# Routed SwiGLU and int8 layer: 16 sorted token tiles run as 19 masked tile-expert pairs, with the element-wise work spread anew

**Profiler page.** The page is one execution under the profiler, slowest core; times in us unless marked ns, Lnnn a source line. Parts: engine busy times, 40 slices in busy tenths (PEclk is TensorE's granted clock), DMA queues, the critical chain, the costliest instruction groups (busy, mean ns, idle before and its releaser), DMA issues.

```text
span 196.3 us, 3424 instructions
## 1 busy us (share of the span) xinstructions
PE 155.2 (79%) x854; PEld 84.8 (43%) x864; DVE 152.6 (78%) x387; ACT 119.0 (61%) x241; POOL 108.6 (55%) x144
## 2 busy tenths in 40 slices
PE   0080397799989999999999999999999999995400
PEld 0080394344455554545545545535445455442200
DVE  2923799787999797798897897977988987887930
ACT  2479998556486856766666667577666646437200
POOL 4007677851323366656665674665566556665780
PEclk9996579999999999999999999999999999999995
DMA  3896698752000010110001101101101011100030
GB/s 44 324 390 205 148 324 298 209 165 39 3 0 0 3 45 3 50 40 17 1 0 57 53 0 53 53 0 55 53 1 55 3 53 53 53 3 37 17 118 0
DMA packets 6285, 14.86 MB, mean 76 GB/s; under 512 B 1343, under 2 KB 1343, under 8 KB 6272
## 3 DMA queue, kind: packets, MB, share of 16 engines
q0 software_dynamic: 3040, 9.18, 14.1%
q1 hardware_dynamic: 2944, 5.51, 8.5%
q10 hardware_dynamic: 288, 0.00, 0.1%
HBM read 10.49 MB, written 4.98 MB: 79 GB/s over the span
## 4 chain that ended last, share of the span: by engine, by line
PE 35%; DVE 33%; issue 12%; ACT 9%; DMA 6%; POOL 2%; DVEq 1%; SPq 0%; POOLq 0%; ACTq 0%
DVE xn L720 9%; PE ps_acc L555 7%; DVE x L687 6%; PE ps_xT L486 5%; ACT ahi L435 5%; PE ps_aT L486 4%; DMA ctx_sb<-in_ctx_dram 4%; DVE wt L763 4%; PE ps_y L513 3%; PE ps_y L512 3%; PE ps_y L511 3%; DVE small L855 2%; PE ps_h L511 2%; DMA xg<-in_x_dram,gather_row 2%; DVE small L848 2%
## 5 line engine op out<-in xcount | busy, mean ns | idle before, releaser
L511 PE MATMUL ps_h<-wt,xhi 128*128 x76 | 28.8, 379 | 1.4 <-DVE wt L763 1.1
L411 ACT ACTIVATE xc<-x,small 128x512 f32<-128x512 f32 x19 | 13.7, 722 | 26.0 <-DVE small L691 26.0
L512 PE MATMUL ps_h<-wt,xlo 128*128 x76 | 28.8, 379 | 0.0
L513 PE MATMUL ps_h<-wt,xhi 128*128 x76 | 28.8, 379 | 0.0
L280 POOL TENSOR_TENSOR small<-small,half 128x1 f32<-128x1 f32 x19 | 10.7, 563 | 32.1 <-DVE small L702 32.1
L261 POOL DMA_INDIRECT xg<-in_x_dram,gather_row x19 | 18.7, 985 | 17.1 <-DVE no_token L677 12.2
L511 PE MATMUL ps_y<-wt,ahi 128*128 x72 | 27.3, 379 | 0.0
L512 PE MATMUL ps_y<-wt,alo 128*128 x72 | 27.3, 379 | 0.0
L513 PE MATMUL ps_y<-wt,ahi 128*128 x72 | 27.3, 379 | 0.0
L268 POOL TENSOR_TENSOR small<-small,half 128x1 f32<-128x1 f32 x19 | 10.7, 564 | 26.0 <-DVE small L713 26.0
L289 POOL TENSOR_TENSOR x1b<-x,bias_row 128x512 f32<-128x512 f32 x19 | 24.1, 1267 | 1.3 <-DVE o L870 1.0
(11 more groups left out here) (150 smaller groups left out, 332.8 us busy)
## 6 DMA issues: line engine op xcount, KB each, us to landing
ctx_sb<-in_ctx_dram SPq DMA_DIRECT2D x3, 1024.0 KB, 10.3
ctx_sb<-in_ctx_dram SPq DMA_DIRECT2D x2, 512.0 KB, 12.8
ffn_sb<-in_L_ffn_weight_dram SPq DMA_DIRECT2D x1, 1024.0 KB, 6.2
xg<-in_x_dram,gather_row POOLq DMA_INDIRECT x19, 3.9
bias_in<-in_L_ffn_bias_dram SPq DMA_DIRECT2D x1, 256.0 KB, 7.7
out_dram<-o,row_now POOLq DMA_INDIRECT x16, 2.8
out_dram<-yt,scatter_row POOLq DMA_INDIRECT x2, 2.2
gates<-in_g_xattn_dram ACTq DMA_DIRECT2D x1, 0.5 KB, 2.7
```

Of the source, the lines that this page charges most:

```text
L511: pe.matmul(bank_out[:, :], lhs_hi, w_hi, start=(c == 0), stop=False)
L512: pe.matmul(bank_out[:, :], lhs_lo, w_hi, start=False, stop=False)
L513: mm = pe.matmul(bank_out[:, :], lhs_hi, w_lo, start=False, stop=(c == K - 1))
```

**Starting point.**

| what | value |
|---|---|
| median of 3 runs | 198.67 us (198.24 to 198.89) |
| span of the profiled execution | 196.3 us |
| PE busy | 155.2 us (79%) |
| DVE busy | 152.6 us (78%) |
| ACT busy | 119.0 us (61%) |
| POOL busy | 108.6 us (55%) |
| turns of x on PE (L486 ps_xT), 19 tiles | 12.8 us |
| int8 products on PE (L555), 19 tiles | 17.6 us |
| norm of x on DVE (L720), 19 tiles | 20.7 us |

**Reference program.**

```python
x = x + tanh(g_xattn) * routed_swiglu(layernorm(x), ids, ctx, ctx, ctx)
x = x + tanh(g_ffn) * int8_linear(layernorm(x), weight, bias)

# routed_swiglu, for the tokens of expert e
g = silu(h @ Wg[e].T); u = h @ Wu[e].T; y = (g * u) @ Wd[e].T
# int8_linear
w_q = round(weight / w_scale)          # scale per output row
x_q = round(x / x_scale)               # scale per token
y = (x_q @ w_q.T) * x_scale * w_scale + bias
```

**Patch.**

- The 16 tiles are now full: tokens are sorted and packed with no padding. A tile that holds tokens of two experts is run once for each, and J = 16 + 4 - 1 = 19 pairs (tile, expert) are run. The result of a pair is multiplied by a mask (`y_coef`) and added to the tile's x in place. Gather, first norm, turn and split of x, second norm, rounding, int8 product, sum and scatter run once per tile, 16 times.
- Each expert has its own weight scale, from the sum of squares of its weights (one matmul with ones over the lanes). Units are of 1024 columns, 8 of them: 4 for experts 0 and 1 are turned ahead of the pipeline, 4 inside steps 0 and 1; units 3 to 7 share one pair of PSUM banks. The first product waits for 2 units.
- Both norms' statistics are `bn_stats`/`bn_aggr` on VectorE, in place of sums and squares on ScalarE. The norm of x and the rounding move from VectorE to GpSimd, as do the rounding and the diagonal scaling of the int8 weight. All sums are on GpSimd.
- The routing has fewer steps, its slots' product comes ahead of the weight turns on TensorE, and no tile count per expert is rounded up.
- Tanh comes after the squares on ScalarE. The loop is unrolled fully (23 steps).

```diff
-    NT = N // P + E - 1
+    T = N // P
+    J = T + E - 1
-        UNIT_BANKS = [bank[n] for n in ("u0", "u1", "aT", "y", "h", "acc")]
+        ps_h, ps_u, ps_ya, ps_x, ps_q = bank("h", 2), bank("u", 2), bank("ya", 2), bank("x"), bank("q")
+        ps_y, ps_acc = ps_ya[:, 0:D], ps_ya[:, D:2 * D]
+        UNIT_BANKS = [ps_u, ps_h, ps_ya, ps_u, ps_u, ps_u, ps_u, ps_u]
...
 gpsimd
+            for s in range(STEPS):
+                if s + 2 < T:
+                    x_rstd(s + 2)
+                    x_norm(s + 2)
+                if s + 7 < T:
+                    gather(s + 7)
+                if 0 <= s - 5 < T:
+                    x1_rstd(s - 5)
+                    biased(s - 5)
+                if 0 <= s - 8 < T:
+                    scatter(s - 8)
+                if 0 <= s - 5 < T:
+                    rounded(s - 5)
+                if s == 5:
+                    ffn_scaled()
+                if 0 <= s - 7 < T:
+                    summed(s - 7)
...
 scalar
+            square(0)
+            square(1)
+            unit_high(0)
+            unit_high(1)
+            square(2)
+            x_high(0)
+            unit_high(2)
+            square(3)
+            unit_high(3)
+            square(4)
+            act.wait_ge(gates_in, 32)
+            act.activation(gates[:, 2:4], gates[:, 0:2], ACT.Tanh).then_inc(tanh_done, 1)
+            for s in range(STEPS):
+                if s + 1 < T:
+                    x_high(s + 1)
+                if 0 <= s - 5 < T:
+                    x1_centre(s - 5)
+                if 0 <= s - 6 < T:
+                    quantized(s - 6)
+                if s < J:
+                    silu(s)
+                if s < 2:
+                    unit_high(4 + 2 * s)
+                    unit_high(5 + 2 * s)
+                if s < J:
+                    a_high(s)
...
 tensor
+            for s in range(STEPS):
+                if 0 <= s - 7 < T:
+                    int8_product(s - 7)
+                if 0 <= s - 6 < T:
+                    turn_rounded(s - 6)
+                if s + 1 < T:
+                    turn_x(s + 1)
+                if s < J:
+                    e0[s] = first_product(s)
+                if s < 2:
+                    unit(4 + 2 * s)
+                    unit(5 + 2 * s)
+                if s == 6:
+                    ffn_weight_turned()
+                if 0 <= s - 1 < J:
+                    second_product(s - 1, e0[s - 1])
+                if s < J:
+                    turn_a(s)
...
 vector
+            def first_residual(j):
+                dve.wait_ge(R["y"], j + 1)
+                if j == 0:
+                    dve.wait_ge(scales, Y_COEF)
+                    row = xg[:, 0, :]
+                else:
+                    t = dve.value_load(pair_ti[0:1, j:j + 1], min_val=0, max_val=T - 1)
+                    row = xg[:, bass.ds(t, 1), :].rearrange("p a d -> p (a d)")
+                after(dve, R["x1"], j)
+                dve.scalar_tensor_tensor(out=row, in0=ps_y, scalar=y_coef[:, j:j + 1], in1=row,
+                                         op0=ALU.mult, op1=ALU.add).then_inc(R["x1"], 1)
+            for s in range(STEPS):
+                if 0 <= s - 5 < T:
+                    x1_stats(s - 5)
+                if s + 2 < T:
+                    x_stats(s + 2)
+                if s == 0:
+                    norm(3)
+                    pair_scales()
+                if s + 1 < T:
+                    x_low(s + 1)
+                if 0 <= s - 5 < T:
+                    x1_amax(s - 5)
+                if s < J:
+                    gated(s)
+                if 0 <= s - 7 < T:
+                    second_scaled(s - 7)
+                if s < 2:
+                    unit_low(4 + 2 * s)
+                    unit_low(5 + 2 * s)
+                if s == 4:
+                    ffn_steps()
+                if 0 <= s - 1 < J:
+                    first_residual(s - 1)
+                if s < J:
+                    a_low(s)
```

More of the change, by code:

```diff
@@ L113, in routed_swiglu_and_int8_ffn @@
[L113 to L123, removed]
-        UNIT_BANKS = [bank[n] for n in ("u0", "u1", "aT", "y", "h", "acc")]
+        xg = sb("xg", [P, T, D], f32)
@@ new lines, in routed_swiglu_and_int8_ffn @@
+        rtot = sb("rtot", [P, T], f32)
+        xs = sb("xs", [P, T], f32)
+        xn = [sb(f"xn{b}", [P, D], f32) for b in range(2)]
+        sil = [sb(f"sil{b}", [P, D], f32) for b in range(2)]
+        ahi = [sb(f"ahi{b}", [P, D], f16) for b in range(2)]
+        alo = [sb(f"alo{b}", [P, D], f16) for b in range(2)]
+        xc = [sb(f"xc{b}", [P, D], f32) for b in range(2)]
+        t_ = [sb(f"t{b}", [P, D], f32) for b in range(2)]
+        q_ = [sb(f"q{b}", [P, D], bf16) for b in range(2)]
@@ new lines, in routed_swiglu_and_int8_ffn, with bank @@
+        yt = [sb(f"yt{b}", [P, D], f32) for b in range(2)]
+        x1b = [sb(f"x1b{b}", [P, D], f32) for b in range(3)]
+        o_ = [sb(f"o{b}", [P, D], f32) for b in range(2)]
+        def bank(name, n=1):
+            return es.enter_context(nc.psum_tensor(f"ps_{name}", [P, n * D], f32))
+        ps_h, ps_u, ps_ya, ps_x, ps_q = bank("h", 2), bank("u", 2), bank("ya", 2), bank("x"), bank("q")
+        ps_y, ps_acc = ps_ya[:, 0:D], ps_ya[:, D:2 * D]
+        UNIT_BANKS = [ps_u, ps_h, ps_ya, ps_u, ps_u, ps_u, ps_u, ps_u]
@@ L132, in routed_swiglu_and_int8_ffn @@
+        dve_consts = sem("dve_consts")
         route = sem("route")
[L133 to L139, removed]
+        GE, GE_SUM, ONEHOT, SEEN, PLACE, PLACE_OWN, SLOT_F, SLOT, LANE, TILE_HOT, LANE_HOT, ROW_OF = range(1, 13)
@@ L154, in after @@
+        ffn_ready, step_ready, bias_ready = sem("ffn_ready"), sem("step_ready"), sem("bias_ready")
+        names = ("bn1 mv1 ve1 rs1 xn xT xhi xlo h silu a aT ahi alo y x1 bn2 mv2 ve2 rs2 xc amax m127 rtot "
+                 "t tT q acc xs yt x1b o")
+        R = {n: sem(f"{n}_done") for n in names.split()}
         def after(eng, s, n):
-            if not (isinstance(n, int) and n <= 0):
+            if n > 0:
                 eng.wait_ge(s, n)
-        EARLY = len(gathered_first)
-        LOOP0, LOOP1, LAST = 6, 14, NT + 5
@@ L161, in routed_swiglu_and_int8_ffn @@
[L161 to L210, removed]
@@ L219, in _, with rows @@
         def _(sp):
[L220 to L228, removed]
+            def rows(e):
+                return ctx[e, :, :].rearrange("(c p) j -> p c j", p=P)
+            sp.dma_start(ctx_sb[:, 0, 0:K // 2, :], rows(0)[:, 0:K // 2, :]).then_inc(ctx_in[0], 16)
+            sp.dma_start(ctx_sb[:, 0, K // 2:K, :], rows(0)[:, K // 2:K, :]).then_inc(ctx_in[E], 16)
+            for e in range(1, E):
+                sp.dma_start(ctx_sb[:, e, :, :], rows(e)).then_inc(ctx_in[e], 16)
+            sp.dma_start(gates[:, 0:1], g_xattn.rearrange("(a n) -> a n", a=1).to_broadcast([P, 1]))\
+              .then_inc(gates_in, 16)
+            sp.dma_start(gates[:, 1:2], g_ffn.rearrange("(a n) -> a n", a=1).to_broadcast([P, 1]))\
+              .then_inc(gates_in, 16)
+            sp.wait_ge(gathered[2], 16)
             sp.dma_start(ffn_sb[:, :, :], ffn_weight.rearrange("(c p) j -> p c j", p=P)).then_inc(ffn_in, 16)
@@ L332, in _, with biased @@
-            steps(gp, stages)
-            gp.wait_ge(scattered[0], 16 * ((NT + 1) // 2))
-            gp.wait_ge(scattered[1], 16 * (NT // 2))
+            x_rstd(0)
+            x_norm(0)
+            gather(3)
+            x_rstd(1)
+            x_norm(1)
+            for t in range(4, 7):
+                gather(t)
+            def biased(i):
+                if i == 0:
+                    gp.wait_ge(bias_ready, 1)
+                gp.wait_ge(R["x1"], i + E)
+                after(gp, R["o"], i - 2)
+                gp.tensor_tensor(x1b[i % 3][:, :], xg[:, i, :], bias_row[:, :], ALU.add).then_inc(R["x1b"], 1)
@@ new lines, in silu @@
+            def silu(j):
+                b = j % 2
+                act.wait_ge(R["h"], j + 1)
+                after(act, R["aT"], j - 1)
+                if j == 0:
+                    act.wait_ge(first_scaled, 2)
+                    by = first_bits[:, 0:1].bitcast(f32)
+                else:
+                    act.wait_ge(scales, INV_H)
+                    by = inv_h_bits[:, j:j + 1].bitcast(f32)
+                act.activation(sil[b][:, :], ps_h[:, b * D:(b + 1) * D], ACT.Silu, scale=by)\
+                   .then_inc(R["silu"], 1)
@@ new lines, in a_high, with x1_centre @@
+            def a_high(j):
+                b = j % 2
+                act.wait_ge(R["aT"], j + 1)
+                after(act, R["y"], j - 1)
+                act.activation(ahi[b][:, :], ps_h[:, b * D:(b + 1) * D], ACT.Copy).then_inc(R["ahi"], 1)
+            def x1_centre(i):
+                act.wait_ge(R["mv2"], i + 1)
+                after(act, R["t"], i - 1)
+                act.activation(xc[i % 2][:, :], xg[:, i, :], ACT.Identity, bias=mv2[:, i, 0:1], scale=-1.0)\
+                   .then_inc(R["xc"], 1)
@@ L392, in _ @@
[L392 to L413 removed]
```

(183 more changed lines are left out.)

868 lines of the change are left out of this document (355 added, 513 removed).

**After the run.** The edit cost 11.0% of the run time.

The changed kernel takes 220.63 us (219.41 to 221.6, 4 runs) against 198.78 us for the kernel before in the same comparison. The ratio is 1.110, with a 95% interval of 1.106 to 1.115: it is slower by 22 us. The span of the profiled execution is 218.3 us against 196.3.

A forecast was written before the change was run, and what follows sets the result against it. TensorE was taken to bound the middle; start near 50, five steps near 6.6 us plus 5, eight near 7.7, four near 7, last residual about 181, end about 14: span about 195, time 197.5 us, range 190 to 205.

The forecast's parts named there:

- steps 2 to 6: Five steps after the start, by TensorE's work: near 6.6 us each, with 5 us more for the int8 weight.
- steps 7 to 14: The eight full steps in the middle, by TensorE's work: near 7.7 us each.
- The rival: GpSimd's fixed order, rounding last: TensorE waits 0.5 us in each of nine full steps, 202 us; chance of slower 0.38.
- The step length: In the middle TensorE bounds the kernel, busy 19.15 of 20 us; one step takes 7.69 us.
- The int8 weight: Its preparation, counted within the five steps near 6.6 us: 5 us more.
- The start: First product near 26, gaining 6 us; half or more given back in steps 0 and 1; step 2 starts near 50.
- The tail: After the last residual: shrinks from 18 us to about 14, as the last tile starts its second norm earlier.
- The three tiles less: First and last steps: about 5 us less TensorE work, shortening these steps to about 6.6 to 7 us.

The follow-up runs named there:

- four edits: Kernel after the change plus rounding first on GpSimd, int8 weight two steps earlier, all weight units ahead of the pipeline, last three sums on VectorE: 202.67 us.

**Why the prediction was wrong.**

The prediction was 197.5 us, faster by 0.6%, in a range of 190 to 205, and the kernel took 220.63.

**The main cause, in one sentence.** GpSimd got the rounding of each tile late in its work of a step, behind a bias sum of 1.26 us and, from step 8 on, a scatter of 1.08 us, and TensorE, which turns that tile ahead of nearly all else of a step, waited for it; moving only that rounding forward in GpSimd's order took the time from 220.63 to 210.33 us, 10.3 us of the 22. Giving the rounding back to VectorE did the same (210.28 us).

**The step that failed.** The forecast let TensorE's own work set the length of every step and left waits for GpSimd out of the sum. Against its terms the span came out 23.3 us too long: the silu of step 2 came 2 us late, steps 2 to 6 took 44.7 us in place of 38, steps 7 to 14 took 67.2 in place of 61.6, from the silu of step 15 to the last residual it was 2.7 us more, and behind it 20.3 in place of 14. The largest part that one edit takes away is the wait for GpSimd: it alone takes 8.2 us off steps 7 to 14.

**The rival was the right mechanism, and mis-sized.** The prediction named just this order as its strongest way to the other side, with 0.5 us in each of nine steps and 202 us as the result. That is 4.5 us, where the order was worth 10.3. I had the durations right or too long (0.70 us for a rounding and 0.76 for a norm, against an estimate of 0.85). What I missed is that a wait brings others with it. In the long steps TensorE waited 2.3, 2.3, 1.0 and 1.0 us for the tile, and behind the last three of these stood 0.9 to 1.0 us of issue gap ahead of the first product. With the rounding moved forward the waits fell by 5.8 us and the issue gaps by 2.7, 8.5 us together, of the 9.3 that the steps from 2 to 18 got shorter. Behind the two longest waits the first product ran at the lower of TensorE's two clock levels, 1.2 GHz: the matmuls then followed each other every 0.43 us in place of 0.215 at 2.4 GHz. The stretch from 100 to 120 us has a mean granted clock of 0.91, and 1.00 with the rounding moved forward. The stretch from 80 to 100 us has 0.83 in both kernels, as the 3.1 us wait for the int8 weight stands in it too. (The whole run has 0.882 against 0.959 before, but that counts the start and the tail as well.)

The clock around the second of these waits, which ends at 114.05 (busy time by stretch; the granted clock is the third number from the end):

```profile
112.00:114.00 2.00, 0.00 (x0) 0.00 (x0) 1.93 (x5) 0.00 (x0) 1.77 (x4) 1.00 0.11 41
114.00:116.00 2.00, 0.97 (x9) 0.74 (x10) 0.94 (x5) 1.07 (x2) 1.89 (x3) 0.89 0.23 90
116.00:118.00 2.00, 2.00 (x6) 0.69 (x6) 1.17 (x4) 0.62 (x2) 2.00 (x3) 0.50 0.00 0
```

The first matmuls of the first product behind it, 0.40 to 0.43 us apart in their starts (start us, us, engine, line):

```profile
115.87 0.60 PE L515 MATMUL ps_h<-wt,xhi 128*128 x1 [0.98 <-issue]
...
116.27 0.63 PE L516 MATMUL ps_h<-wt,xlo 128*128 x1
...
116.69 0.63 PE L517 MATMUL ps_h<-wt,xhi 128*128 x1
...
117.12 0.63 PE L515 MATMUL ps_h<-wt,xhi 128*128 x1
```

The Trainium skill, in "TensorE: Matmul & The Clock Gate", section "HAM oscillation — how this bites in real kernels", describes this pattern for waits on a DMA: the engine is throttled in a wait and the next burst of matmuls starts cold. The trace agrees for the two waits of 2.3 us, with GpSimd in place of the DMA, though here the clock fell only behind the wait, after eight short turns and 0.98 us of idle in the rows above; ahead of the first of them TensorE had also waited 1.6 us for the gated value. Behind the two waits of 1.0 us the clock stayed at 1.00 (120 to 160 us).

**The step length: its cause was misread.** I took a step of 7.69 us as TensorE's own work, because TensorE was busy 19.15 us of 20. But the waits of the kernel before list 8.1 us, in 15 steps, in which TensorE stood still for the norm of x on VectorE, 0.54 us each. With that norm on GpSimd and the statistics in `bn_stats`, the undisturbed steps after take 7.1 to 7.2 us. This is a real gain of some 0.5 us per step that I had not counted: with the rounding moved forward, steps 9 to 18 ran at 7.21 us. Which of the two moves brings it was not run apart. In the kernel after, the long steps ate it up, and the mean of steps 9 to 18 is 7.69 us as before. That this is close to the step lengths of the forecast is luck: a gain and a loss that it both missed cancel there.

**The int8 weight: counted as 5 us of TensorE work, and it cost more.** From the silu of step 5 to that of step 7 the kernel takes 25.1 us, where before it takes 15.4 (there the weight is prepared in steps 0 to 4, the longest of which, step 3, takes 9.5 us). A maximum over all four rows at once holds VectorE for 2.28 us, GpSimd spends 4.1 us on the scaling and rounding, and the first int8 product waits 3.1 us for ScalarE's copy of the turned weight. With the preparation two steps earlier, and nothing else, the kernel took 215.50 us, 5.1 us less. With the rounding moved forward as well it was 207.99 us, 2.3 us less than with the rounding alone; between the silus of steps 2 and 18 the traces give 3.5 us (120.7 against 124.3). So 2.3 to 3.5 us are a cost of its own. Whether the rest is shared with the late rounding, or is the spread between starts, is open.

**The start: right in its shape, too early in one term.** I put the first product near 26 us; it came at 29.14. The x of the first tile was split by 24.8 us, but TensorE's order has the fourth expert's norm ahead of the first product, and that waits for ScalarE's last square until 27.7. Then the first product ran at half clock (granted clock 0.55 from 20 to 35 us). I had said that half or more of the early gain is given back in steps 0 and 1, and the start of step 2 near 50: its silu came at 55.93, where 50 means a silu near 54. I had taken the four units in one pair of banks for the cause. With all units ahead of the pipeline in three pairs the silu of step 2 came only 2.6 us earlier and the time was 219.62 us. The waits for the units were nearly gone (1.0 us in place of 5.4), but in step 0 TensorE then waited 3.1 us for the gated value, as VectorE had other work ahead of it. So most of the 8.7 us by which step 2 comes late is left unexplained. VectorE's order in step 0, the norms ahead of the first product and the half clock are candidates that the traces show; they were not tried.

**The tail: the wrong way.** I expected 14 us from the last residual to the end in place of 18. It took 218.3 - 197.97 = 20.3 us. After the last residual GpSimd still had four sums and four scatters to do, one behind the other. The last three of each in the chain of waits (start us, us, what):

```profile
204.21 1.24 POOL o L299
...
206.23 1.01 POOL out_dram L304
...
207.27 1.28 POOL o L299
...
209.34 0.99 POOL out_dram L304
...
210.35 1.29 POOL o L299
...
212.42 0.99 POOL out_dram L304
```

A sum of two tiles takes 1.27 us on GpSimd and 0.69 us on VectorE, where the kernel before did its last three (one of them took 1.26). With the last three sums on VectorE and the three other edits, the time from the silu of step 18 to the end was 26.7 us, against 29.8 in the kernel with the rounding forward and the int8 weight earlier alone; the weight units are long done by then. The int8 products of the last two tiles also ran longer, 1.86 and 1.89 us against 1.02 before, at a mean granted clock of 0.52 from 200 to 218 us; what that adds to the tail was not tried. The Trainium skill's "GPSIMD Engine Reference", section "4.1 Engine selection", says that GpSimd is about twice as slow for two-input operations and roughly at line rate for one-input ones; the trace agrees in the first half, with 1.27 against 0.69 us. For one input it shows a gap: the rounding took 0.70 us on GpSimd against 0.49 on VectorE before, 1.4 times as long.

**What held.** The three tiles less do shorten steps at both ends: the silus of steps 2 to 4 are 6.1 us apart (55.93, 61.98, 68.08), a little less than the 6.6 foretold. What is open: of the 22 us, 18 were taken back by four edits, and the last 4 have no tested cause. By the traces they lie in the start: in the kernel with four edits the silu of step 2 comes 6.4 us later than before (53.56 against 47.19), the steps from 2 to 18 take 2.8 us less (120.7 against 123.6), and from there to the end it is 1.1 us more (26.7 against 25.6).

**What to carry to other kernels.**

When work moves to an engine with room, ask not only how long it takes there but where in that engine's order it lands, and who waits for it first. An engine at 56% can hold up one at 74%, and the cheapest remedy is to put the item that the bottleneck needs next ahead of those that nobody waits for (here 10.3 us for moving one call).
Before calling a nearly full engine the bound, read its list of waits: 0.5 us per step was hidden in a share of 96%. And price a wait of TensorE at more than its length, as it can bring an issue gap and a stretch at half clock.
One-time preparations belong into steps in which the engines that do them are idle, not into the step in which a further stage begins.

**What the runs showed of the hardware.**

- The gap ahead of the first product, idle that the profile puts down to issue, is 0.0 to 0.4 us in steps in which TensorE had not waited, and 0.9 to 1.0 us behind three of the four long waits for the rounded tile. With the waits for the rounded tile gone it fell from 4.2 us in total to 1.5. That it is the read of two registers from memory, which is exposed when TensorE's queue has run dry, is argued from the program, not shown.
- A rounding or norm of 128x512 float32 with one tensor input took 0.70 and 0.76 us on GpSimd, a sum of two 1.27 us, and one power on a single column 0.56 us.
